# Keys and queries kept once as 32-bit words and split beside the attention

**Profile.** One profiled execution on the slowest core, in us unless ns is written; L12 is line 12 of the kernel. 1 busy time (PEld: TensorE's weight loads), 2 busy tenths in 40 slices (PEclk: granted clock), 3 DMA queues, 4 the chain that ended last, 5 costly groups with the idle time before them and its releaser, 6 DMA issues. The chain is left out here.

```text
span 2383.7 us, 46535 instructions
## 1 busy us (share of the span) xinstructions
PE 2140.4 (90%) x18192; PEld 1863.8 (78%) x18192; DVE 1566.9 (66%) x2084; ACT 1279.4 (54%) x1530; POOL 104.5 (4%) x122
## 2 busy tenths in 40 slices
PE   8999999978899888988888989898898989889995
PEld 6888888867888777877777878787787878867774
DVE  4444433338777767777777787787777878746666
ACT  4333323337666656666666676676666667632221
POOL 1000001113000000000000000000000000020000
PEclk9999999998999989999999999999999999989997
DMA  8565458779999999999999999999999999973320
GB/s 269 172 206 176 137 154 278 245 240 221 227 222 228 228 220 220 217 222 223 222 225 214 224 231 217 217 220 238 215 219 224 220 236 214 210 233 95 88 87 28
DMA packets 1211628, 487.54 MB, mean 205 GB/s; under 512 B 1004292, under 2 KB 1168164, under 8 KB 1211460
## 3 DMA queue, kind: packets, MB, share of 16 engines
q1 hardware_dynamic: 1200932, 447.63, 87.2%
q0 software_dynamic: 10528, 37.37, 4.9%
HBM read 135.18 MB, written 98.08 MB: 98 GB/s over the span
## 5 line engine op out<-in xcount | busy, mean ns | idle before, releaser
L814 PE MATMUL out_acc<-values_hi,probs_t 128*128 128x129 f16 (+1 forms) x7680 | 739.9, 227 | 145.0 <-DMA probs_t<-probs_pair 135.3
L814 PEld LDWEIGHTS out_acc<-values_hi,probs_t 128*128 128x128 f16 (+1 forms) x7680 | 616.6, 100 | 186.7 <-DMA probs_t<-probs_pair 129.2
L814 PE MATMUL out_acc<-values_lo,probs_t 128*128 128x128 f16 (+1 forms) x3840 | 705.2, 224 | 0.0
L900 DVE SCALAR_TENSOR_TENSOR probs_pair<-probs,probs_pair 128x1858 f16<-128x1858 f32 x256 | 534.3, 2087 | 1.8 <-ACT probs_pair L853 1.8
L845 ACT ACTIVATE probs<-scores_b,row_shift 128x833 f32<-128x833 f32 x256 | 244.7, 956 | 492.5 <-DVE row_shift L896 492.5
L798 PE MATMUL scores_a<-keys_area,queries_area 128*128 128x512 f32 x1536 | 429.1, 415 | 34.8 <-issue 27.7
L891 DVE TENSOR_REDUCE piece_mins<-scores_a 128x1 f32<-128x1024 f32 x256 | 312.3, 1220 | 214.9 <-PE scores_a L798 214.9
L853 ACT ACTIVATE probs_pair<-probs 128x1858 f16<-128x1858 f32 x256 | 449.8, 1757 | 5.0 <-DMA probs_t<-probs_pair 4.9
L814 PEld LDWEIGHTS out_acc<-values_lo,probs_t 128*128 128x128 f16 (+1 forms) x3840 | 391.8, 102 | 0.0
L798 PE MATMUL scores_b<-keys_area,queries_area 128*128 128x512 f32 (+1 forms) x1536 | 337.9, 355 | 9.5 <-ACT probs L845 9.5
L798 PEld LDWEIGHTS scores_a<-keys_area,queries_area 128*128 128x128 f32 x1536 | 278.5, 195 | 81.5 <-issue 28.6
(11 more groups left out here) (161 smaller groups left out, 1829.1 us busy)
## 6 DMA issues: line engine op xcount, KB each, us to landing
queries_scratch<-hidden_third SPq DMA_DIRECT2D x64, 512.0 KB, 4.1
queries_area<-queries_scratch SPq DMA_DIRECT2D x64, 512.0 KB, 4.4
keys_area<-keys_scratch SPq DMA_DIRECT2D x32, 929.0 KB, 7.0
keys_scratch<-kv_slots SPq DMA_DIRECT2D x48, 512.0 KB
heads_scratch<-out_rows SPq DMA_DIRECT2D x64, 256.0 KB, 2.8
raw_area<-heads_scratch SPq DMA_DIRECT2D x64, 256.0 KB, 2.8
values_scratch<-kv_slots SPq DMA_DIRECT2D x56, 256.0 KB
values_raw<-values_scratch SPq DMA_DIRECT2D x16, 896.0 KB
```

The costliest lines, as they stand in the source:

```text
L814: last = nc.tensor.matmul(oacc[:, c % 2, 0:cols], pt[0:n, c % 4, p * CHUNKS + k, :], rhs[0:n, head, k, 0:cols], start=k == 0 and term == 0 ...
L900: nc.vector.scalar_tensor_tensor(out=pq[:, c % 4, PCOLS:PCOLS + KCOLS], in0=pf[:, c % 2, :], scalar=P_SCALE, in1=pq[:, c % 4, 0:KCOLS], op ...
```

**Old kernel.**

- median of 3 runs: 2385.51 us (2384.59 to 2387.86)
- profiled execution, own time: 2385.29 us
- its span: 2383.7 us
- PE, DVE, ACT busy: 90%, 66%, 54% of the span
- granted PE clock, mean: 0.960
- DMA: 487.54 MB, mean 205 GB/s; SyncE's queue 447.63 MB, 87.2% of 16 engines' span
- HBM read, written: 135.18 MB, 98.08 MB

**Reference program.**

```python
def _L0_xattn_ref(latents, context, Wq, Wk, Wv, Wo):
    hidden_states = jnp.concatenate([context, latents], axis=1)
    q = (latents @ Wq).reshape(b, q_len, N_KV_HEADS, N_GROUPS, HEAD_DIM)
    k = (hidden_states @ Wk).reshape(b, kv_len, N_KV_HEADS, HEAD_DIM)
    v = (hidden_states @ Wv).reshape(b, kv_len, N_KV_HEADS, HEAD_DIM)
    scores = jnp.einsum('bqhgd,bkhd->bhgqk', q, k) * scale
    attn = jax.nn.softmax(scores.astype(jnp.float32), axis=-1).astype(q.dtype)
    out = jnp.einsum('bhgqk,bkhd->bqhgd', attn, v)
    return out.reshape(b, q_len, N_HEADS * HEAD_DIM) @ Wo
...
x = x + _L0_xattn_ref(_layernorm(x), ctx_4096, Wq, Wk, Wv, Wo)
x = x + _L0_ffn_ref(_layernorm(x), ...)
```

**Change tried.**

`keys_scratch` and `queries_scratch` hold one 32-bit word per element instead of two parts. The projections store the product itself (keys copied by DVE, queries scaled by ACT), and the split moves into `attend`: a new area `fresh_area` takes one raw head of keys and two raw groups of queries, ACT writes the high part and DVE the low part, for keys in four pieces in blocks 4 to 7 of the head before, for queries once in block 2 of each four. The first head's keys and first queries are split ahead of the first scores. PE waits for the splits (`q_lo`, `k_lo`) instead of the loads. `fresh_area` also takes the place of `hidden_third` in the projections, and two of its quarters that of two weight buffers in the output stage.

```diff
-    k_scr = nc.dram_tensor("keys_scratch", (B, KVH, D, 2, KCOLS), F32, kind="Internal").ap()
+    k_scr = nc.dram_tensor("keys_scratch", (B, KVH, D, KCOLS), F32, kind="Internal").ap()
-    q_scr = nc.dram_tensor("queries_scratch", (B, HEADS, D, 2, TOK), F32, kind="Internal").ap()
+    q_scr = nc.dram_tensor("queries_scratch", (B, HEADS, D, TOK), F32, kind="Internal").ap()
...
+        self.fresh = sb("fresh_area", 2 * KC * 512)
+        self.kraw = self.fresh[:, 0:KCOLS].bitcast(F32)
+        self.qraw = self.fresh[:, 2048:2048 + 4 * TOK].rearrange("p (j a n) -> p j a n", j=2, a=2).bitcast(F32)
...
                             if i < KVH:
-                                nc.vector.tensor_tensor(k_out(s, cols)[:, LO, :], op[:, s, 0:cols], k_out(s, cols)[:, HI, :].bitcast(F32),
-                                                        ALU.subtract).then_inc(o_lo, 1)
+                                dve.wait_ge(o_done, OUTS * b + (OUTS + o + 1))
+                                slot_free(dve, b, o)
+                                nc.vector.tensor_copy(k_out(s, cols), op[:, s, 0:cols]).then_inc(o_lo, 1)
...
-                    nc.scalar.activation(qrows[:, par, HI, half * 512:(half + 1) * 512], op[:, 2 * par + half, :], ACT.Copy, scale=-SCALE).then_inc(qh_taken, 1)
+                    nc.scalar.activation(qrows[:, par, half * 512:(half + 1) * 512], op[:, 2 * par + half, :], ACT.Copy, scale=-SCALE).then_inc(q_taken, 1)
...
+KSTEPS, KSTEP = 4, 512
+Q_AT = 2
...
+        def k_pieces(t, c):
+            k = c % HEAD - 4
+            nxt = c // HEAD + 1
+            return [(nxt, k)] if c < ROUND_U and 0 <= k < KSTEPS and head_exists(t, nxt) else []
...
+        def q_next(t, c):
+            return c < ROUND_U and c % UNITS == Q_AT and exists(t, c - Q_AT + UNITS)
...
                 if c % UNITS == 0 and exists(t, c + UNITS):
-                    held(b_done, count(t, c))
+                    odd = (c // UNITS + 1) % 2
+                    held(q_lo, count(t, c, 1, UNITS))
                     i = t * (ROUND_U // UNITS) + (c // UNITS + 1)
-                    sp.dma_start(qs[(c // UNITS + 1) % 2].rearrange("p a h n -> p a (h n)").bitcast(F32),
-                                   q_rows[bass.ds(i * 2, 2), :, :].rearrange("a p n -> p a n")).then_inc(q_ld[(c // UNITS + 1) % 2], 16)
+                    sp.dma_start(sh.qraw[:, odd], q_rows[bass.ds(i * 2, 2), :, :].rearrange("a p n -> p a n")).then_inc(q_ld[odd], 16)
                 if c % HEAD == 1 and head_exists(t, c // HEAD + 1):
-                    held(b_done, count(t, c, HEAD, HEAD))
-                    for h in (HI, LO):
-                        sp.dma_start(ks[:, par, h, :].bitcast(F32),
-                                       k_rows[bass.ds(j + 1, 1), :, h * KCOLS:(h + 1) * KCOLS].rearrange("o p n -> (o p) n")).then_inc(k_ld[par], 16)
+                    held(k_lo, count(t, c, KSTEPS, HEAD, KSTEPS))
+                    sp.dma_start(sh.kraw, k_rows[bass.ds(j + 1, 1), :, :].rearrange("o p n -> (o p) n")).then_inc(k_ld, 16)
...
                     if c % UNITS == 0:
-                        odd = (c // UNITS) % 2
-                        wait(pe, q_ld[odd], count(t, c, 16, 2 * UNITS, 16 * odd))
+                        pe.wait_ge(q_lo, count(t, c, 1, UNITS, 1))
                     if c % HEAD == 0:
-                        wait(pe, k_ld[c // HEAD], count(t, c, 32, ROUND_U, 32 * (c // HEAD)))
+                        pe.wait_ge(k_lo, count(t, c, KSTEPS, HEAD, KSTEPS))
...
+            def hi_of_keys(t, nxt, k):
+                if k == 0:
+                    if nxt == 0:
+                        act.wait_ge(sh.k_first, 16)
+                    else:
+                        act.wait_ge(k_ld, t * 32 + 16 * nxt)
+                        wait(act, b_done, t * ROUND_U + HEAD * (nxt - 1))
+                nc.scalar.activation(ks[:, nxt % 2, HI, k_cols(k)], sh.kraw[:, k_cols(k)], ACT.Copy).then_inc(k_hi, 1)
+
+            def hi_of_queries(t, n):
+                if isinstance(t, int) and t == 0 and n == 0:
+                    act.wait_ge(sh.q_first, 16)
+                else:
+                    act.wait_ge(q_ld[n % 2], t * 64 + 16 * ((n + 1) // 2))
+                    wait(act, b_done, t * ROUND_U + UNITS * (n - 1))
+                nc.scalar.activation(qs[n % 2][:, :, HI, :], sh.qraw[:, n % 2], ACT.Copy).then_inc(q_hi, 1)
...
                 for nxt, k in v_pieces(t, c):
                     hi_of_values(t, nxt, k)
+                for nxt, k in k_pieces(t, c):
+                    hi_of_keys(t, nxt, k)
+                if q_next(t, c):
+                    hi_of_queries(t, c // UNITS + 1)
...
+            def lo_of_keys(t, nxt, k):
+                dve.wait_ge(k_hi, t * (2 * KSTEPS) + (KSTEPS * nxt + k + 1))
+                nc.vector.tensor_tensor(ks[:, nxt % 2, LO, k_cols(k)], sh.kraw[:, k_cols(k)], ks[:, nxt % 2, HI, k_cols(k)].bitcast(F32),
+                                        ALU.subtract).then_inc(k_lo, 1)
+
+            def lo_of_queries(t, n):
+                dve.wait_ge(q_hi, t * 8 + (n + 1))
+                nc.vector.tensor_tensor(qs[n % 2][:, :, LO, :], sh.qraw[:, n % 2], qs[n % 2][:, :, HI, :].bitcast(F32), ALU.subtract).then_inc(q_lo, 1)
...
                 for nxt, k in v_pieces(t, c):
                     lo_of_values(t, nxt, k)
+                for nxt, k in k_pieces(t, c):
+                    lo_of_keys(t, nxt, k)
+                if q_next(t, c):
+                    lo_of_queries(t, c // UNITS + 1)
```

More of the change, by code:

```diff
@@ L54, in __init__ @@
         self.raw = sb("raw_area", 2 * HID, F32)
+        self.fresh = sb("fresh_area", 2 * KC * 512)
+        self.kraw = self.fresh[:, 0:KCOLS].bitcast(F32)
+        self.qraw = self.fresh[:, 2048:2048 + 4 * TOK].rearrange("p (j a n) -> p j a n", j=2, a=2).bitcast(F32)
         self.vs = stack.enter_context(nc.sbuf_tensor("value_scales", [P, B, 2], F32))
         self.o_ld, self.o_st = [sem(f"heads_loaded{p}") for p in range(2)], [sem(f"o_stored{p}") for p in range(2)]
-        self.k_ld, self.q_ld = [sem(f"k_loaded{p}") for p in range(2)], [sem(f"q_loaded{p}") for p in range(2)]
+        self.q_ld = [sem(f"q_loaded{p}") for p in range(2)]
         self.k_first, self.q_first = sem("first_k_loaded"), sem("first_q_loaded")
@@ L66, in q_split @@
         return self.queries[:, par * 4 * TOK:(par + 1) * 4 * TOK].rearrange("p (a h n) -> p a h n", a=2, h=2)
-FIRST_LOADS = 3
+FIRST_LOADS = 2
 def first_load(eng, sh, n, k_scr, q_scr):
-    if n < 2:
-        eng.dma_start(sh.k_split()[:, 0, n].bitcast(F32), k_scr[0, 0, :, n]).then_inc(sh.k_first, 16)
+    if n == 0:
+        eng.dma_start(sh.kraw, k_scr[0, 0]).then_inc(sh.k_first, 16)
     else:
-        eng.dma_start(sh.q_split(0).rearrange("p a h n -> p a (h n)").bitcast(F32), q_scr[0, 0:2].rearrange("a p h n -> p a (h n)")).then_inc(sh.q_first, 16)
+        eng.dma_start(sh.qraw[:, 0], q_scr[0, 0:2].rearrange("a p n -> p a n")).then_inc(sh.q_first, 16)
 def project(nc, sem, sh, x, ctx_t, wq, wk, wv, k_scr, v_scr, q_scr, m_scr):
@@ L90, in project @@
     OUTS = n
+    TILES = OUTS - KVH * len(blocks)
     outs_of = [[(base[k] + i, i % 4) for i in range(KVH + blocks[k][1])] for k in range(len(blocks))]
@@ L119, in project @@
         wvs = sb("wv_split", [P, 2, KC, KVH * D], F32R)
-        third = sb("hidden_third", [P, 2 * KC * 512], F32R)
         hs = [area.rearrange("p (h k n) -> p h k n", h=2, k=KC)
-              for area in (sh.keys[:, 0:2 * KC * 512], sh.keys[:, 2 * KC * 512:4 * KC * 512], third[:], sh.queries[:])]
+              for area in (sh.keys[:, 0:2 * KC * 512], sh.keys[:, 2 * KC * 512:4 * KC * 512], sh.fresh[:], sh.queries[:])]
         hst = sb("hidden_t_tail", [P, 2, KC, B, TPAD], F32R)
@@ L127, in project @@
         slots = sb("kv_slots", [P, 4, 1024], F32R)
-        qrows = third[:].rearrange("p (j h n) -> p j h n", j=2, h=2)
-        rawk = sb("raw_wk", [P, KC, KVH * D], F32)
+        qrows = sb("q_rows", [P, 2, B * TOK], F32)
+        rawk = qrows[:].rearrange("p j n -> p (j n)").rearrange("p (k n) -> p k n", k=KC)
         vmx = sb("value_max", [P, B, CHUNKS], F32)
@@ L143, in project @@
         xt_done, h_hi, h_lo = sem("x_transposed"), sem("hidden_hi"), sem("hidden_lo")
-        o_done, o_hi, o_lo = sem("o_done"), sem("o_hi"), sem("o_lo")
+        o_done, v_copied, o_lo = sem("o_done"), sem("v_copied"), sem("o_lo")
         xt_copied = sem("xt_copied")
@@ L149, in project @@
         q_st = sh.q_st
-        qh_taken = sem("q_hi_taken")
         vmx_zero, top_ready, top_st, top_ld, scale_step = (sem(s) for s in ("value_max_zeroed", "top_ready", "top_stored", "top_loaded", "scale_step"))
@@ L159, in k_out, with slot_free, values_before @@
         def k_out(s, cols):
-            return slots[:, s, 0:2 * cols].rearrange("p (h n) -> p h n", h=2)
+            return slots[:, s, 0:cols].bitcast(F32)
         def v_out(s):
             return slots[:, s, 0:KVH * D].bitcast(F32)
+        def slot_free(eng, b, o):
+            s = banks[o]
```

(103 more changed lines are left out.)

**After the run.** The kernel now needs 2.4% less time.

The changed kernel took 2330.34 us (median of 4 runs, 2324.52 to 2335.14) against 2386.69 us (4 runs, 2384.59 to 2388.83): ratio 0.9763, 95% interval 0.9737 to 0.9788, some 56 us less. The forecast was 2315 us.

The account below looks back on a forecast made before the run. The prediction took the queue sending the attention's transposes as the limit, 92.5 us per head after the change, with DVE close at 90. Its sum: 2385 - 64 + 4 - 10, about 2315 us, range 2270 to 2355.

Parts of the forecast that it names:

- The queue as the limit: Attention: PE's waits end with transposed probabilities, 135 us, all sent by one queue; transfers leave 92.5 us per head.
- The worth of the lighter queue, 96 us: Attention: halved key and query loads take 2.0 MB per head off the queue, 6 us; over 16 heads 96 us.
- A third of it lost to the splits on DVE: Attention: new splits bring DVE to 90 us per head, near the transfers' 92.5; a third lost, 64 us left.
- The first splits, 4 us once: Ahead of the first scores: the first splits cost about 4 us, once.
- Clock, 10 us on top: PE in the attention: stalls that no longer slow the clock return about 10 us.
- The way to a slower kernel, waits for late loads: Attention: late loads, 2 us wait in each of 64 query splits, kernel near 2420 us; chance of slower 0.08.

**Why the time came out close and its terms did not.**

The main cause: the attention of this kernel moves at the pace of the one DMA queue that issues its 256 transposes of the probabilities, and halving the loads of keys and queries on that queue made the mean transpose 0.23 us shorter, 5.38 us before and 5.15 after, which over 256 is 59 of the 61 us that the attention lost. With the key loads alone halved the kernel took 29 to 36 us less, with the query loads alone 20 to 28 us less; by their ratios 33 + 24 = 57, and the whole change brought 56 us, 2386.69 to 2330.34. The same count by the mean transpose gives 36 us for the keys alone and only 15 for the queries alone, where the loads of keys and values also took 9 us less of the queue; so it isn't exact for each half. All runs have one queue on the same DMA engines; whether its pace is set by the issuing of a transpose or by the 16 DMA engines, whose share was 1.13, wasn't told apart.

**The queue as the limit: right.** It was read from PE waiting 135 us for transposes, and from a DMA share of 1.13 while PE worked 352.6 of 400 us. With the transposes cut to 24 of 30 chunks in the changed kernel, it fell from 2330.34 to 2242.58 us, and PE's wait for them from 560 to 1900 us from 89 to 13 us. The queue isn't the limit at every moment: in that stretch it waited 60 us for DVE's pairs before the change and 64 after. The Trainium skill, "DMA: Bandwidth & Descriptors", section "Issuing engines are not separate DMA queues", says that DMAs run on the same 16 engines and interleave, whichever engine started them. Loads and transposes of the attention are all issued by SyncE here, so no run shows the part on several issuing engines; that the two kinds get in each other's way the traces do show: a transpose took 8.64 us on the mean behind a full key load and 4.88 behind one of 32 columns.

**The worth of the lighter queue, 96 us: mis-sized; 56 were measured.** The forecast put 5.6 us on 1.86 MB of keys, from one transpose of 10.32 us behind a key load, against 4.7 for one of an undisturbed pair. That transpose was the longest of the 256. On the mean of 14 heads it was 8.64 us, and the neighbours in quiet places 5.0, so 3.6 us; against the run with 32-column loads, 3.8. Then the forecast carried this rate over to the queries, where it fits less: their halving shortened the transposes in the groups behind them from 5.38 to 5.07 us, about 1.5 us per head where the rate gave 3.2. By these means the term comes to (8.64 - 6.52 + 1.5) x 16 = 58 us.

**A third of it lost to the splits on DVE: wrong.** The forecast set DVE at 90 us per head, against 92.5 of the queue, and took a loss from their nearness. With splits of two columns and the loads as they are, the changed kernel took 2327.95 us, against 2330.34 with full ones (ratios to before 0.9744 and 0.9763, the intervals overlap). With the splits added to the kernel before, and nothing else, it took 2390.92 us, 1.0012 of before (1.0000 to 1.0024), 0 to 6 us. The changed kernel takes 94.4 us per head, and the time in which DVE waits anyway took the splits in: with the splits added to the kernel before, DVE spent 22.8 us on them in 400 and waited 38.5 us for scores instead of 59.2.

These two errors had opposite signs: 40 us too much gain from the lighter queue, and 32 us too much taken off for the splits. The sum, 2315 us, came within 15 us of the time by that luck, and not because both terms were right.

**The first splits, 4 us once: not seen.** The first row shift came at 525.7 us, 2.7 us earlier than before. The projections' changes and the splits can't be told apart there.

**Clock, 10 us on top: counted twice.** The granted clock rose from 0.95 to 0.97, and the same 18192 matmuls kept PE busy 2120 us instead of 2140. But the whole gain is already found in the transposes' pace and in the two halved loads, so nothing is left for the clock. No run changed the clock alone.

**The way to a slower kernel, waits for late loads: did not come.** The forecast's rival had ACT wait 2 us for each load of queries and the kernel end near 2420 us. ACT shows no wait for loads of keys or queries among the waits from 560 to 2050 us; its only wait for a load in the attention is that for the values, 15.9 us over 14.

**What to carry to other kernels.**

A queue's price for a transfer is taken as the mean over every place where it occurs, with the shortest and the longest beside it; one row of a timeline may be the extreme. Work moved onto engines that wait for that queue can be nearly free, as the splits were here (0 to 6 us), so a loss for "two limits close together" needs a row that shows it. Where one queue sets the pace, look first at what fills it: here 16 transposes took 82 of 94 us per head, and all remaining loads of keys and queries together only about 3 (45 us over 16 heads, with those loads cut to 32 columns).

**What the runs showed of the hardware.**

- A transpose of 128 x 3840 16-bit values (0.98 MB) took 5.0 us of the queue in the median of the changed kernel, with other traffic around it, 196 GB/s (worked out), and 4.4 at the shortest of any run with all 30 chunks. Its mean fell only from 5.15 to 5.02 when nearly all loads of keys and queries were gone. The Trainium skill, "DMA: Bandwidth & Descriptors", section "Latency and other measured facts", states 261 GB/s for transposes with a non-contiguous middle dimension and some 350 to 400 for contiguous ones. This case's transposes are slower than either, 222 GB/s at the shortest.
- The cost of a load behind which a transpose stands is not its bytes at one rate: halving 1.86 MB of keys (two DMAs made one) made the transposes behind them 2.1 us per head shorter, halving 2.1 MB of queries spread over four loads 1.5.
- In every run PE stood still for 4 to 6 us five times between 560 and 2000 us with nothing that the profile shows to wait for (27.9 us over 5 in the changed kernel), whatever was changed. In the changed kernel these stops end at 901.5, 1090.4, 1279.4, 1467.7 and 1656.0 us, some 189 us apart, which is two heads or one turn of the attention's loop. What they are stays open; it wasn't tried.
